# Neighbour maximum: VectorE takes a tile's first pair ahead of the next search, and PE a quad's second pair ahead of the transposes

## The chip, the cores and the metric

One core of a Trainium2 chip. The metric is the device time of one launch in microseconds, the median of the runs shown; lower is better. TensorE is called PE, VectorE DVE, ScalarE ACT, GpSimd POOL and SyncE SP, as in the profile.

## The reference

Four graph layers on 8192 nodes with 128 features each and one dense int32 adjacency matrix `adj` (8192 x 8192, symmetric, ones on the diagonal, some 0.4% of the entries set). The first layer takes, feature by feature, the maximum over a node's neighbours:

```python
mask = adj != 0
def body(_, mrows):
    vals = jnp.max(jnp.where(mrows[:, :, None], X[None, :, :], neg), axis=1)
    has_nbr = jnp.any(mrows, axis=1)
    return (None, jnp.where(has_nbr[:, None], vals, jnp.zeros((), X.dtype)))
_, out = lax.scan(body, None, mask.reshape(n // CHUNK, CHUNK, n))
...
x = _layernorm(x + _L0_gnn_ref(x, adj), axis=-1)
```

Three attention layers on the same mask follow, each with a residual and a layer norm. The change touches the first layer alone.

## The kernel before

`neighbour_max` walks the 64 tiles of 128 rows of `adj`. Four tiles make a quad. For each node it collects its neighbours in two ways and takes the maximum of both.

*The lone neighbours.* The columns of `adj` are seen in groups of 16. Where a group's first set bit, in a row, is handled as a "first", PE sums the rows of x that belong to it (`sum_pair`, L493 to L505: six matmuls, three bf16 parts of x for each of two column blocks), and VectorE takes the running maximum over the column blocks (`pair`, L592 to L602). A tile has eight such pairs, `step(0)` to `step(7)` on VectorE and `e` 0 to 7 on PE; they work on the quad before. A quad's 32 pairs end in `top`; `merge` (L616) folds its two halves, PE transposes the result (`turn_top`, L507) into a buffer that it shares with the transposes of adjacency rows, and VectorE takes it into the result (`take_top`, L621). The first pair of a quad is a copy (L600).

*The other neighbours.* VectorE searches the counts that PE made of the tile before (`tally`, L480) for the groups that hold more than one, sorts out up to 24 of them (the lines with `extracts` in VectorE's `phase`, L654 to L769) and writes their row numbers to `idx`. GpSimd gathers these rows of x into `ring` by indirect DMAs, one for each slot (`tile`, L362): six into the upper half of the first twelve slots, six into their lower half, then three and, where a count asks for them, more. VectorE takes the maximum over the ring (`larger`, `into`; the lines with `finishes`), for the tile three behind.

*The order of the work* is written out by hand, engine by engine, and held by semaphores:

- SP loads the next tile's rows in four pieces; each waits until PE has transposed the piece before it (L301 to L304).
- PE, for each tile and each `e` of eight (`phase`, L514): eight transposes of adjacency rows into `tp[e % 2]` (`turn`, L464), the two matmuls that prepare the next pair (`firsts_of`, L486), the sums of this pair (`sum_pair`), and from `e` = 2 on the counts (`count`). The sums have one buffer in PSUM: PE waits for `sums_used`, which VectorE's `pair` sends. At a quad's first tile (`tops`) PE also transposes the folded maximum behind the first pair, and before it transposes adjacency rows into that buffer again, at `e` = 1, it waits for `top_used`.
- ACT evacuates the transposes as signs (`stage`, L427) and PE's prepared pairs (`lone_pair`, L411), in turn; it also makes `opens` (L420), which the search needs, and issues the stores of the mask (L437).
- VectorE, at the start of a tile: the quad's `merge` if there is one, the ring's first maximum (L677, which sends `upper_free`), the search's first three instructions (L681 to L683), then `step(0)`, the quad's `take_top`, more of the ring, `step(1)`, the release of the counts' PSUM (L701, `cnt_used`), the ring's `into` (L703, `lower_free`), and so on through `step(7)`.
- GpSimd gathers for a tile when `idx_ready` and `upper_free` are there, goes on to the lower half with `lower_free`, and is paced by PE's transposes besides:

```python
                def follow(part):
                    if paced:
                        hold(pool, transposed, t * 8 + LATER * 8 + part)
...
                for part in range(2):
                    follow(part)
                    gather(k, HALF // 2 + 3 * part, 3, gathered)
                report()
                hold(pool, lower_free, t + 1)
                for part in range(3):
                    follow(2 + part)
                    gather(k, 2 * part, 2, gathered)
```

`LATER` is 2, so the last two of these gathers wait for the fourth block of transposes (`e` = 3) of the tile that PE is at.

Of the kernel before, what the change touches and what calls it, by code (L numbers as in the profile page):

```python
# [39 lines left out]
TC = CI // P  # L40
# [140 lines left out]
def neighbour_max(nc, x, adj, mask_t, x_ext, nm, deg, consts, constants):  # L181
# [14 lines left out]
    with ExitStack() as ctx:  # L196
# [209 lines left out]
        @block.scalar  # L406
        def _(act):
            act.sem_inc(evacuated, 2)
            act.wait_ge(opens_free, 1)

            def lone_pair(p, b):  # L411

                hold(act, first_made, p + 1)
                nc.scalar.activation(lone[:, b, :, :], first_ps[:, :, :], ACT.Relu, saturate=False).then_inc(lone_made, 1)  # L414

            def phase(t, q, k, turn=True, needs=True, pairs=None, quad=None):

                if 1 <= t <= T:
                    act.wait_ge(counted, t)
                    nc.scalar.activation(opens[:, :, 1:WPG], before, ACT.Relu, bias=top_bit[:, 0:1], scale=-TOP_BIT).then_inc(opens_made, 1)  # L420
                for e in range(8):
                    if turn:
                        if k == 0 and e == 0:
                            if quad > 0:
                                act.wait_ge(stage_out[q], quad * STORES * 16)
                        hold(act, transposed, t * 8 + e + 1)
                        nc.scalar.activation(stage[:, q, e * TRB:(e + 1) * TRB, k * P:(k + 1) * P],  # L427
                                             tp[e % 2][:, :, :].bitcast(U16), ACT.Sign, saturate=False).then_inc(evacuated, 1)
                    if e == NEED_AT and needs:
                        hold(act, need_summed, t - 1)  # L430
                        nc.scalar.activation(need_i[0:1, k % 2, :], need_ps, ACT.Copy).then_inc(need_in, 1)
                    if pairs is not None and e + 1 in pairs[1]:
                        lone_pair(pairs[0] + e + 1, (e + 1) % 2)
                    if e in STORE_AT and t >= TC:
                        store(t // TC - 1, k * len(STORE_AT) + STORE_AT.index(e))

            def store(quad, piece):  # L437

                if piece == 0:
                    act.wait_ge(evacuated, 2 + (quad + 1) * TC * 8)  # L440
                g = T // STORES
                rows = mask_t[quad, :, piece * g * CI:(piece + 1) * g * CI]
                act.dma_start(rows, stage[:, quad % 2, piece * g:(piece + 1) * g, :].rearrange("p a b -> p (a b)").bitcast(U8)).then_inc(stage_out[quad % 2], 16)

            for k in range(TC):
                phase(k, 0, k, needs=k >= 2, pairs=(-8, {8}) if k == TC - 1 else None, quad=0)
            for k in range(TC):
                phase(TC + k, 1, k, pairs=(8 * k, set(range(1, 9))), quad=0)
            for it in range(1, NC // 2):
                for q in range(2):  # L450
                    for k in range(TC):
                        phase((it * 2 + q) * TC + k, q, k, pairs=((it * 2 + q - 1) * 32 + 8 * k, set(range(1, 9))), quad=it)
            for k in range(TC):
                phase(T + k, 0, k, turn=False, needs=k < 2, pairs=((NC - 1) * 32 + 8 * k, set(range(1, 9 if k < TC - 1 else 8))))
            for q in range(2):
                act.wait_ge(stage_out[q], NC // 2 * STORES * 16)
            act.wait_ge(missed_shared, 1)
            nc.scalar.activation(flag[:, :], missed_all[:, :], ACT.Copy).then_inc(flag_ready, 1)

        @block.tensor  # L460
        def _(pe):
# [52 lines left out]
            def phase(t, q, k, turns=True, needs=True, quad=None, tops=True):  # L514

                for e in range(8):
                    if turns:
                        if e == NEED_AT + 1 and needs:
                            hold(pe, need_in, t - 1)
                        if e == 1 and k == 0 and quad is not None and tops:  # L520
                            hold(pe, top_used, quad)
                        turn(t, e)
                    if e == NEED_AT and needs:
                        if not turns and k == 0:
                            hold(pe, top_used, quad)
                        rows_in_need(t - 2, k, turns)
                    n = 8 * k + e
                    if quad is not None:
                        p = quad * 32 + n
                        if k == 0 and e == 0 and tops:  # L530
                            firsts_of(p + 1, 1 - q, n + 1)
                            sum_pair(p, n % 2, n)
                            hold(pe, evacuated, t * 8 + 2 if turns else T * 8 + 2)
                            turn_top(quad - 1)
                        else:
                            if n + 1 < 32:
                                firsts_of(p + 1, 1 - q, n + 1)
                            elif turns:
                                firsts_of(p + 1, q, 0)
                            sum_pair(p, n % 2, n, not turns)  # L540
                    elif k == TC - 1 and e == 7:
                        hold(pe, evacuated, t * 8 + 8 + 2)
                        for a in range(2):
                            last = nc.tensor.matmul(first_ps[:, a, :], firsts[:, :], stage[:, q, a, :], start=True, stop=True)
                        last.then_inc(first_made, 1)
                    if turns and e >= 2:
                        if e == 2:
                            hold(pe, cnt_used, t + 1)
                        hold(pe, evacuated, t * 8 + COUNT_AT[e][-1] + 1 + 2)
                        for block_ in COUNT_AT[e]:  # L550
                            last = count(q, k, block_)
                        if e == 7:
                            last.then_inc(counted, 1)
# [14 lines left out]
        def _(dve):  # L568
# [85 lines left out]
            def phase(t, k, extracts=True, finishes=True, quad=None, tops=True):  # L654
# [17 lines left out]

                if tops:
                    merge(quad - 1)
                if finishes:
                    hold(dve, gathered, (old + 1) * 16 * SIZES[0])
                    larger(0, 0, h // 2, h // 2).then_inc(upper_free, 1)  # L677
                if extracts:
                    hold(dve, counted, s + 1)
                    hold(dve, opens_made, s + 1)  # L680
                    steps.did(nc.vector.tensor_tensor(out=bits(by_group(high)), in0=bits(code_ps), in1=bits(opens[:, :, :]), op=ALU.bitwise_and))  # L681
                    side.did(nc.vector.tensor_scalar(junk, cnt, -1.0, 0.0, ALU.add, ALU.max))
                    side.did(nc.vector.tensor_reduce(deg[:, bass.ds(s, 1)], cnt, axis=AXX, op=ALU.add))  # L683
                if tops:
                    hold(dve, top_merged, quad)
                step(0)
                if tops:
                    take_top(quad - 1)
                if finishes:
# [1296 lines left out]
```

## Time and profile before

| | |
|---|---|
| median of 3 runs | 5450.86 us (5445.77 to 5473.49) |
| the profiled execution's own time | 5458.25 us |
| its span | 5456.5 us |
| DVE busy | 4324.0 us (79%) |
| PE busy | 4577.9 us (84%) |
| TensorE clock granted, mean | 0.924 of full speed |

The page divides the span by engines and instructions; the first 2250 us are the neighbour maximum, the rest are the three attention layers. In the timeline of an engine each row is: start and duration in us, engine, line, operation, what it writes and reads, count, and in brackets the idle time before it with what ended it ("remote" is a release that the profile can't put down to an instruction of the core, "issue" one that it can't put down to anything). The ends of matmuls are modelled.

### The profile page before, as it was taken

What the parts mean: (1) busy time and instruction counts of PE and PEld (TensorE: products, weight loads), DVE (VectorE), ACT (ScalarE), POOL (GpSimd) and SP (SyncE); (2) the same over time, 40 slices, a digit from 0 to 9 for tenths busy, and PEclk for the clock granted to TensorE, in tenths of its full rate; (3) what the DMA queues carried; (4) which work ended last, traced back from release to release, by engine and by line L of the source; (5) the groups of instructions that cost most, each with busy time, mean ns of one, the idle gap of its engine ahead of it and who ended that gap; (6) DMA issues with size and microseconds to landing.
All of it is one profiled execution on the core that took longest, in us unless ns stands there. A gap on an engine that the chain in (4) does not pass through costs nothing. (4 is left out here: it accounts for less than half of the span.)

```text
span 5456.5 us, 68136 instructions
## 1 busy us (share of the span) xinstructions
PE 4577.9 (84%) x22263; PEld 2176.4 (40%) x22263; DVE 4324.0 (79%) x7560; ACT 2209.8 (40%) x2430; POOL 1209.0 (22%) x1341
## 2 busy tenths in 40 slices
PE   4667776677767766679999999899999999999999
PEld 3333333333333333323443333454444445444444
DVE  6666676667667766778888888889999987999998
ACT  3444454445444444298888889410000001000000
POOL 5455444444444554200000000000000000000000
PEclk6888888888888988879999999999999999999999
DMA  7555555555555554232323333122222202212220
GB/s 271 186 189 186 187 198 171 186 187 195 185 177 190 195 176 163 94 127 106 126 108 127 112 115 117 51 113 85 73 81 83 81 8 98 104 69 96 77 95 15
DMA packets 181680, 709.72 MB, mean 130 GB/s; under 512 B 31152, under 2 KB 39856, under 8 KB 132208
## 3 DMA queue, kind: packets, MB, share of 16 engines
q1 hardware_dynamic: 110816, 566.01, 29.2%
q0 software_dynamic: 33744, 73.21, 4.2%
q10 hardware_dynamic: 36864, 67.13, 3.5%
q8 instruction: 157, 2.57, 0.2%
q14 instruction: 99, 0.81, 0.0%
HBM read 630.59 MB, written 79.82 MB: 130 GB/s over the span
## 5 line engine op out<-in xcount | busy, mean ns | idle before, releaser
L1744 PE MATMUL bank<-w,GX 128*128 128x512 f32 x4096 | 1768.3, 593 | 4.8 <-DVE w L1859 4.8
L1859 DVE SCALAR_TENSOR_TENSOR w<-q,E,m 128x512 f32<-128x512 f32 x2048 | 1472.5, 760 | 130.3 <-PE bank L1744 39.1
L353 POOL DMA_INDIRECT ring<-x_ext,idx x1051 | 1036.4, 986 | 1087.5 <-DVE X L614 331.5
L1744 PEld LDWEIGHTS bank<-w,GX 128*128 128x128 f32 x4096 | 777.7, 191 | 975.3 <-issue 975.2
L602 DVE TENSOR_TENSOR top<-top,sums 128x1024 f32<-128x1024 f32 x484 | 589.5, 1218 | 647.3 <-remote 377.9
L504 PE MATMUL sums<-lone,xs 128*128 128x512 fp8e4 x3000 | 844.6, 424 | 249.7 <-DVE top L602 173.9
L1194 PE MATMUL acc<-w,GX 128*128 128x512 f32 x2048 | 939.7, 605 | 66.0 <-DVE w L1452 62.8
L427 ACT ACTIVATE stage<-tp 128x1024 fp8e4<-128x1024 uint16 x512 | 524.0, 1025 | 1088.3 <-remote 641.6
L1452 DVE SCALAR_TENSOR_TENSOR w<-q,E,u 128x1024 f32<-128x1024 f32 x512 | 635.5, 1277 | 1.9 <-PE acc L1194 1.8
L504 PEld LDWEIGHTS sums<-lone,xs 128*128 128x128 bf16 x3000 | 292.6, 106 | 783.7 <-issue 580.1
L1194 PEld LDWEIGHTS acc<-w,GX 128*128 128x128 f32 x2048 | 372.0, 190 | 564.8 <-issue 413.0
L414 ACT ACTIVATE lone<-first_ps 128x1024 fp8e4<-128x1024 f32 x512 | 522.0, 1019 | 93.1 <-remote 42.2
L1225 ACT ACTIVATE above<-q,nd 128x1024 fp8e4<-128x1024 f32 x488 | 516.3, 1139 | 0.0
L1236 ACT ACTIVATE u<-ell,ndd 128x1024 fp8e4<-128x1024 f32 x448 | 477.8, 1139 | 44.0 <-DVE w L1452 43.8
L490 PE MATMUL first_ps<-stage,firsts 128*128 128x512 fp8e4 x1022 | 349.4, 428 | 165.1 <-ACT lone L414 137.9
L471 PE MATMUL tp<-ident_b,adjb 128*128 128x128 bf16 x4096 | 364.9, 238 | 130.7 <-issue 66.7
L1756 ACT ACTIVATE num<-bank 128x512 f32<-128x512 f32 x32 | 19.1, 597 | 1006.2 <-PE bank L1744 1006.2
L1709 POOL TENSOR_TENSOR lone_part<-mean_w,nohas 128x512 f32<-128x512 f32 x32 | 37.7, 1180 | 1583.8 <-DVEq L1817 1561.0
L471 PEld LDWEIGHTS tp<-ident_b,adjb 128*128 128x128 bf16 x4096 | 278.0, 107 | 182.4 <-issue 93.3
L483 PE MATMUL tally<-powers,stage 128*128 128x16 bf16 x4096 | 169.8, 171 | 149.6 <-ACT stage L427 114.7
L483 PEld LDWEIGHTS tally<-powers,stage 128*128 128x128 fp8e4 x4096 | 163.2, 99 | 262.2 <-ACT stage L427 146.7
L607 DVE TENSOR_TENSOR ring<-ring 128x128 f32<-128x128 f32 (+2 forms) x448 | 251.7, 562 | 5.7 <-DMA ring<-x_ext,idx 3.1
(248 smaller groups left out, 2964.2 us busy)
## 6 DMA issues: line engine op xcount, KB each, us to landing
adjb<-in_adj SPq DMA_DIRECT2D x256, 1024.0 KB
m<-mask_t SPq DMA_DIRECT2D x128, 1024.0 KB, 4.8
mask_t<-stage ACTq DMA_DIRECT2D x256, 256.0 KB
den_m<-mask_t SPq DMA_DIRECT2D x64, 1024.0 KB, 7.0
keep_m<-mask_t SPq DMA_DIRECT2D x64, 1024.0 KB, 4.9
ring<-x_ext,idx POOLq DMA_INDIRECT x1051
z<-row_scores SPq DMA_DIRECT2D x30, 256.0 KB, 4.6
xt_rows<-XT SPq DMA_DIRECT2D x8, 512.0 KB, 4.3
```

The source lines that it names most:

```text
L353: pool.indirect_dma_start(ring[:, s, :], None, x_ext, bass.IndirectOffsetOnAxis(ap=idx[:, k, s:s + 1], axis=0)).then_inc(done, 16)
L414: nc.scalar.activation(lone[:, b, :, :], first_ps[:, :, :], ACT.Relu, saturate=False).then_inc(lone_made, 1)
L427: nc.scalar.activation(stage[:, q, e * TRB:(e + 1) * TRB, k * P:(k + 1) * P], tp[e % 2][:, :, :].bitcast(U16), ACT.Sign, saturate=False).t ...
L471: last = nc.tensor.transpose(tp[e % 2][:, i, :], low_half[:, j // PW, j % PW:j % PW + P], ident_b[:, :])
L504: last = nc.tensor.matmul(out[:, a, :], xs[:, part_, 2 * n + a, :], lone[:, b, a, :], start=(part_ == 0), stop=(part_ == 2))
L602: nc.vector.tensor_tensor(out=top[:, :, :], in0=top[:, :, :], in1=sums, op=ALU.max).then_inc(sums_used, 1)
L1194: last = nc.tensor.matmul(acc[:, h, :], GX[:, j, :], w[:, n % WR1, h, :], start=(j == 0), stop=(j == T - 1))
L1225: nc.scalar.activation(above[:, n % AS, :, i, :], qb[:, c % 2, :, :], ACT.Sign, bias=nd[:, j:j + 1], scale=-1.0, saturate=False).then_inc( ...
L1236: nc.scalar.activation(u[:, n % US, :, i, :], ell[:, c % 2, :, :], ACT.Sign, bias=ndd[:, j:j + 1], saturate=False).then_inc(keeps_made, 1)
L1452: nc.vector.scalar_tensor_tensor(out=w[:, n % WR1, :, :], in0=qb[:, c % 2, :, :], scalar=E[:, j:j + 1], in1=u[:, n // GT % US, :, j % GT, ...
L1744: last = nc.tensor.matmul(acc[b][:, :], GX[:, j, :], w[:, j % WR, :], start=(j == 0), stop=(j == T - 1))
L1859: nc.vector.scalar_tensor_tensor(out=w[:, j % WR, :], in0=q, scalar=E[:, j:j + 1], in1=m[:, b, j, :], op0=ALU.max, op1=ALU.mult).then_inc( ...
```

## The change

VectorE's `step(0)`: in the first tile of a quad it moves up to stand behind the `merge`, ahead of the ring's first maximum and of the search's first instructions; in the other tiles it moves up past the search's first three instructions and stays behind the ring's maximum. PE, in the first tile of a quad and at `e` = 1: the transposes of adjacency rows, with their wait for `top_used`, move behind the next pair's `firsts_of` and this pair's `sum_pair`. ACT, in the same place: the evacuation of the prepared pair goes ahead of the evacuation of the transposes. No instruction is added or taken away.

```diff
@@ ACT, phase @@
                 for e in range(8):
+                    lone_first = turn and k == 0 and e == 1 and t >= 2 * TC
+                    if lone_first:
+                        lone_pair(pairs[0] + e + 1, (e + 1) % 2)
                     if turn:
...
-                    if pairs is not None and e + 1 in pairs[1]:
+                    if pairs is not None and e + 1 in pairs[1] and not lone_first:
                         lone_pair(pairs[0] + e + 1, (e + 1) % 2)
@@ PE, phase @@
                 for e in range(8):
-                    if turns:
+                    behind_top = e == 1 and k == 0 and quad is not None and tops
+                    if turns and not behind_top:
                         if e == NEED_AT + 1 and needs:
                             hold(pe, need_in, t - 1)
-                        if e == 1 and k == 0 and quad is not None and tops:
-                            hold(pe, top_used, quad)
                         turn(t, e)
...
+                    if turns and behind_top:
+                        hold(pe, top_used, quad)
+                        turn(t, e)
                     if turns and e >= 2:
@@ VectorE, phase @@
                 if tops:
                     merge(quad - 1)
+                    hold(dve, top_merged, quad)
+                    step(0)
                 if finishes:
                     hold(dve, gathered, (old + 1) * 16 * SIZES[0])
                     larger(0, 0, h // 2, h // 2).then_inc(upper_free, 1)
+                if not tops:
+                    step(0)
                 if extracts:
...
-                if tops:
-                    hold(dve, top_merged, quad)
-                step(0)
                 if tops:
                     take_top(quad - 1)
```

## Rows read from the trace of the kernel before

**Rows 1.** Busy time by stretch; columns as in its first line.
```profile
core 0: us, PE busy (x) PEld busy (x) DVE busy (x) ACT busy (x) POOL busy (x), PEclk, DMA share, GB/s
103.00:2250.00 2147.00, 1507.91 (x11882) 761.02 (x11879) 1473.86 (x3195) 992.97 (x1112) 1073.19 (x1180) 0.86 0.53 181
```
**Rows 2.** Line 602 in that stretch: DVE's idle time before it, us and times.
```profile
  remote: 382.5, 99
  PE sums L504: 220.9, 201
```
**Rows 3.** Timeline of DVE, an ordinary tile (first to sixth pair).
```profile
1024.64 0.95 DVE L607 TENSOR_TENSOR ring<-ring 128x768 f32<-128x768 f32 x1
1025.51 0.68 DVE L681 TENSOR_TENSOR keys<-tally,opens 128x512 int32<-128x512 int32 x1
...
1026.37 1.21 DVE L602 TENSOR_TENSOR top<-top,sums 128x1024 f32<-128x1024 f32 x1
1027.50 0.88 DVE L607 TENSOR_TENSOR ring<-ring 128x384 f32<-128x384 f32 x2
...
1029.22 1.22 DVE L602 TENSOR_TENSOR top<-top,sums 128x1024 f32<-128x1024 f32 x1 [0.71 <-PE sums L504]
...
1032.32 1.21 DVE L602 TENSOR_TENSOR top<-top,sums 128x1024 f32<-128x1024 f32 x1
...
1041.04 1.22 DVE L602 TENSOR_TENSOR top<-top,sums 128x1024 f32<-128x1024 f32 x1 [5.70 <-remote]
...
1046.55 1.22 DVE L602 TENSOR_TENSOR top<-top,sums 128x1024 f32<-128x1024 f32 x1 [2.54 <-PE sums L504]
...
1049.70 1.20 DVE L602 TENSOR_TENSOR top<-top,sums 128x1024 f32<-128x1024 f32 x1
```
**Rows 4.** Timeline of PE, the same tile.
```profile
1024.17 1.46 PE L504 MATMUL sums<-lone,xs 128*128 128x512 fp8e4 x6
...
1027.73 1.46 PE L504 MATMUL sums<-lone,xs 128*128 128x512 fp8e4 x6 [1.22 <-DVE top L602]
...
1030.59 1.46 PE L504 MATMUL sums<-lone,xs 128*128 128x512 fp8e4 x6 [0.32 <-DVE top L602]
...
1032.28 0.61 PE L471 MATMUL tp<-ident_b,adjb 128*128 128x128 bf16 x8
...
1033.68 1.46 PE L504 MATMUL sums<-lone,xs 128*128 128x512 fp8e4 x6 [0.36 <-issue]
...
1043.74 2.77 PE L504 MATMUL sums<-lone,xs 128*128 128x512 fp8e4 x6
```
**Rows 5.** Timeline of POOL, the same tile: first, tenth and eleventh gather.
```profile
1026.56 0.95 POOL L353 DMA_INDIRECT ring<-x_ext,idx  x1 [4.87 <-PE tp L471]
...
1038.36 0.95 POOL L353 DMA_INDIRECT ring<-x_ext,idx  x1 [0.30 <-issue]
1041.68 0.95 POOL L353 DMA_INDIRECT ring<-x_ext,idx  x1 [2.38 <-remote]
```
**Rows 6.** Timeline of ACT, the same tile.
```profile
1040.92 1.02 ACT L427 ACTIVATE stage<-tp 128x1024 fp8e4<-128x1024 uint16 x1 [9.28 <-remote]
...
1041.84 1.02 ACT L414 ACTIVATE lone<-first_ps 128x1024 fp8e4<-128x1024 f32 x1
```
**Rows 7.** Timeline of DVE, a quad's first tile: ring maximum, second and fifth pair.
```profile
781.85 0.95 DVE L607 TENSOR_TENSOR ring<-ring 128x768 f32<-128x768 f32 x1
...
789.15 1.22 DVE L602 TENSOR_TENSOR top<-top,sums 128x1024 f32<-128x1024 f32 x1 [2.83 <-PE sums L504]
...
802.20 1.22 DVE L602 TENSOR_TENSOR top<-top,sums 128x1024 f32<-128x1024 f32 x1 [0.84 <-PE sums L504]
```
**Rows 8.** Timeline of PE, the same quad's tile.
```profile
780.78 1.46 PE L504 MATMUL sums<-lone,xs 128*128 128x512 fp8e4 x6
...
785.45 1.03 PE L471 MATMUL tp<-ident_b,adjb 128*128 128x128 bf16 x8 [2.74 <-DVE X L625]
```
**Rows 9.** Timeline of DVE: a first pair whose sums come late.
```profile
1098.63 1.22 DVE L602 TENSOR_TENSOR top<-top,sums 128x1024 f32<-128x1024 f32 x1 [1.68 <-issue]
```

## The prediction

> **What bounds the kernel now.** I read the stages first, then the idle time of the instruction that the change moves, then one tile of each kind, engine by engine. The stage that the change touches, the neighbour maximum, takes 2147 of 5456 us [rows 1]; nothing outside it is edited, so all that can move is there. VectorE is busy for 1474 us of it and PE for 1508: neither fills it. VectorE's idle time stands mostly before one instruction, the pair's maximum: 382.5 us ended by "remote", 220.9 by PE's sums [rows 2]. A tile has eight pairs, and each is a ring of two: PE can make the next sums only when VectorE has taken the last ones, because they have one buffer.
>
> In an ordinary tile [rows 3, 4] the reader should see three things. First, the second pair (1029.22) waits 0.71 us for its sums, and PE's second sums start at 1027.73, 1.36 after the first pair's start: the ring is tight there, and this is what the change aims at. Second, the fourth sums are shown as done at 1033.68 + 1.46 = 1035.14, and yet VectorE takes them at 1041.04, after 5.70 us. Results of PE that the view shows as finished reach the other engines late. Third, this hold ends when GpSimd's run of gathers ends [rows 5]: ten of them, one each 1.25 us, from 1026.56 to 1038.36, and the eleventh only at 1041.68. Of the 60 tiles that still load adjacency rows behind the first four, 22 show this picture with 5.0 to 6.1 us before the fourth pair; 14 are the first tile of a quad; in most of the other 24 the first sums come late (1098.63, [rows 9]). I take the run of gathers as what holds PE's results back. The run starts 1.0 us after VectorE's first ring maximum is out (1024.64 to about 1025.6, [rows 3, 5]), because that frees the ring's upper half.
>
> So a tile's time is: the ring maximum, the gather run that it starts, and the pairs that remain behind that run. Time saved ahead of the run's end counts only if it lets PE hand over more before the hold begins.
>
> **Ordinary tiles.** Nothing is added; the first pair goes ahead of three instructions of the search, which take 1026.37 - 1025.51 = 0.86 [rows 3]. The first sums are done at 1024.17 + 1.46 = 1025.63 [rows 4], so the pair starts at 1025.65 in place of 1026.37. VectorE then has the pair (1027.50 - 1026.37 = 1.13), the 0.86, and the 1.0 that stood between 1027.50 and the wait: second pair at 1028.64, 0.58 sooner, and its sums, 0.72 sooner, are done by 1028.47. The wait of 0.71 is gone. What is queued behind the first pair on VectorE is the search; its first release, of the counts' PSUM, stands behind the second pair and comes 0.58 sooner too. The ring maximum keeps its place ahead of the pair, so GpSimd's run starts as before.
>
> Is the 0.58 worth anything? The third sums (done 1032.05) reached VectorE by 1032.32; the transposes behind them (done 1032.28 + 0.61 = 1032.89) did not come out until the run ended [rows 3, 4, 5]. The hold began between. With the change these transposes are done at 1032.31, on the early side, so I take them to come out. Two things follow. GpSimd's last two gathers wait for just these transposes (`follow`), so they join the run, which then ends 2 x 1.25 = 2.5 later, at about 1043.5. And ScalarE evacuates them in the hold, and the fourth sums have the time to come out within it, so the fifth pair is ready at 1043.5 in place of 1046.55. The sixth pair then needs two evacuations of ScalarE (0.92 from one to the next, [rows 6]), some 0.5 of PE's matmuls on the next pair, and sums at the low clock, 2.77 [rows 4]: 1043.5 + 1.84 + 0.5 + 2.77 = 1048.6 in place of 1049.70. That is -1.1 a tile, and 22 x -1.1 = **-24**. The bounds: 0 if the transposes stay in; +1.6 if they come out and the fourth sums do not (2.5 for the longer run, less 0.9 for an evacuation done meanwhile); -0.58 if the hold plays no part.
>
> **Tiles whose first sums come late** (24). VectorE waits for the sums anyway, with 1.68 idle [rows 9]; the 0.86 that it did in that wait now comes after the pair, into the wait of 0.71 before the second one: +0.15 each, **+4**; between 0 and +0.86, nearer the first as PE needs the same time for the second sums.
>
> **A quad's first tile** (14). Here the pair goes ahead of the ring maximum too, and PE makes the second sums (and ScalarE the evacuation that feeds the next) ahead of the transposes that wait for VectorE to take the quad's maximum. What it wins: PE stood 2.74 waiting for that, and VectorE 2.83 for the second sums [rows 7, 8]; both waits go. What it costs: the first sums are done at 780.78 + 1.46 = 782.24; pair 1.13 and ring maximum 0.87 follow, so the ring's upper half is free at 784.26 in place of 782.72, and GpSimd's run, with it the hold, starts 1.54 later. And since the second pair no longer comes late, the lower half is free before the first six gathers are out: the run isn't broken after six, as it was in this quad and six others. Priced by the ordinary tile: its fifth pair comes 1046.55 - 1025.6 = 20.95 after the ring maximum, 19.85 with the 1.1; 784.26 + 19.85 = 804.1 against 802.20 [rows 7], +1.9. The other seven quads had a longer run already and lose little, so I take half, +1.0: 14 x 1.0 = **+14**. Bounds: -2.83 (only the wait goes) and +3.0 (784.26 + 20.95 - 802.20).
>
> The order of ScalarE's two evacuations in that tile follows PE's and costs nothing by itself; it is covered while PE waits for VectorE. SP's loads wait for the transposes that are moved; in the quad's tile these follow VectorE's taking of the maximum (785.45 now, [rows 8]) about as before, and the next tile's rows have most of a tile to land.
>
> The sum: -24 + 4 + 14 = **-6 us**. Against the profiled execution's 5458.25 that is 5452; that execution stands 7.4 above the median of the runs, 5450.86, on which I put the forecast: **5445**. A measurement of this kernel can tell about 0.5%, 27 us, from no change: the forecast is "no change that can be told".
>
> **A rule against the reading.** By the rows PE's finished results wait for a run of gathers [rows 3, 4, 5]. The Trainium skill, "SBUF — State Buffer", section "Who interferes with whom", says that DMA does not contend with a compute engine and that PE and ACT never wait on anyone at the memory. By that rule the hold would not be the gathers' doing, and 0.58 in an ordinary tile would be won in full, as in the third rival; the sum would be -53. No row here shows a hold that ends while the run goes on in the ordinary tile, so I weigh it low.
>
> **The rivals.**
> 1. *Swallowed, and the quads pay* (slower). The transposes stay in, the fourth pair still comes at the run's end, and ordinary tiles gain 0. The quads' run starts 1.54 later and isn't broken: two thirds of +3.0, 14 x 2.0 = 28, and +4: +32, **5483**. For it: the picture repeats in 22 tiles, so the hold begins at much the same point of the work each time, and may begin with PE's counting matmuls just behind the third sums instead of at a time. Against it: the hold's start lies behind 1032.05. It decides from the point where the hold begins sooner than the transposes end.
> 2. *A longer run.* The transposes come out, the fourth sums do not: 22 x 1.6 = 35, quads at the full 3.0, 42, and 4: +81, **5532**.
> 3. *Carried through* (faster). The hold does not follow the ring maximum: 22 x -0.58 = -13, and the quads' wait goes without the later run, 14 x -2.83 = -40: -53, **5398**. For it: the quads' two waits are real. Against it: the run starts 1.0 after the ring maximum in both tiles.
>
> **How the numbers follow.** Forecast 0.42, rivals 0.27, 0.13 and 0.18. The forecast's own range is 5415 to 5475, the second term's and the quads' bounds in part. Faster by over 0.5% is below 5424, slower above 5478. Faster: 0.16 of the third rival and 0.09 of the forecast, 0.25. Slower: 0.16 of the first, 0.13 of the second and 0.01 of the forecast, 0.30. Same: 0.45. The range 5400 to 5515 leaves out about half of the third rival and most of the second.
>
> **What would show it.** Right: in ordinary tiles the first pair ahead of the search, no wait at the second, the fourth pair earlier than 15.4 after the ring maximum, a run of 12 gathers, and the fifth pair's 2.54 gone. At the quads: the ring maximum's end 1.5 later or more, the second pair without a wait, runs of ten or more. Wrong: a fourth pair still at 15.4 with a run of ten (rival 1), or at 17.9 (rival 2); runs that start at the same place in the quads; a tile shorter by 0.6 throughout (rival 3).

## The result, and the profile after

The changed kernel takes 5508.3 us in the median of 10 runs (5493.74 to 5523.94); the kernel before, run beside it, 5461.43 (10 runs). The ratio is 1.0088 [1.0072, 1.0104]: slower by 47 us. The profiled execution has a span of 5513.8 us, 57.3 longer than before; 50 of these lie in the neighbour maximum (its last row numbers are written at 2241.8 in place of 2190.4, the third tile's at 91.9 in place of 90.2). The forecast was 5445, "no change that can be told"; the measured time lies inside the stated range, and slower by more than the runs scatter.

The same stretch of the changed kernel, in the view of [rows 1], holds less work of every engine, at a lower granted clock:

```profile
103.00:2250.00 2147.00, 1494.15 (x11737) 747.24 (x11736) 1430.52 (x3152) 977.30 (x1095) 1044.96 (x1154) 0.84 0.53 179
```

The idle time before the pair's maximum there (beside [rows 2]):

```profile
  remote: 446.2, 98
  PE sums L507: 185.2, 165
  issue: 52.1, 57
```

The wait for PE's sums shrank by 36 us, as the change intends; the wait ended by "remote", which is the one behind the gather run, grew by 64. VectorE in the quad's first tile of [rows 7], in the changed kernel's timeline:

```profile
799.28 1.23 DVE L605 COPY top<-sums 128x1024 f32<-128x1024 f32 x1 [0.41 <-PE sums L507]
800.42 0.95 DVE L612 TENSOR_TENSOR ring<-ring 128x768 f32<-128x768 f32 x1
...
803.68 1.21 DVE L607 TENSOR_TENSOR top<-top,sums 128x1024 f32<-128x1024 f32 x1
...
809.51 1.22 DVE L607 TENSOR_TENSOR top<-top,sums 128x1024 f32<-128x1024 f32 x1 [2.68 <-remote]
...
816.88 1.22 DVE L607 TENSOR_TENSOR top<-top,sums 128x1024 f32<-128x1024 f32 x1 [4.34 <-remote]
...
822.10 1.22 DVE L607 TENSOR_TENSOR top<-top,sums 128x1024 f32<-128x1024 f32 x1 [2.24 <-PE sums L507]
```

PE and POOL in the same tile, two timelines of the changed kernel (beside [rows 8] and, of another tile, [rows 5]):

```profile
800.66 1.46 PE L507 MATMUL sums<-lone,xs 128*128 128x512 fp8e4 x6 [0.43 <-DVE top L605]
802.89 1.07 PE L474 MATMUL tp<-ident_b,adjb 128*128 128x128 bf16 x16 [0.78 <-DVE X L630]
```

```profile
802.35 0.95 POOL L353 DMA_INDIRECT ring<-x_ext,idx  x1 [6.86 <-DVE ring L612]
...
813.72 0.95 POOL L353 DMA_INDIRECT ring<-x_ext,idx  x1 [0.30 <-issue]
817.52 0.95 POOL L353 DMA_INDIRECT ring<-x_ext,idx  x1 [2.85 <-PE tp L474]
```

The reader is to see the bargain in five numbers. The waits of 2.83 before the second pair and of 2.74 before PE's transposes [rows 7, 8] are gone (none, and 0.78). But the ring's maximum stands behind the pair, its run of gathers begins at 802.35 and has ten in a row, and the third and fourth pair now wait 2.68 and 4.34 for results that PE shows as finished. From the ring maximum's end (next instruction at 801.29; 782.72 before) the fifth pair is 20.81 away, where it was 19.48; and the ring maximum itself ends 3.1 us behind the tile's row numbers in place of 1.5.

Measured from one tile's row numbers to the next tile's, the 14 quads' first tiles are 37.0 us longer in sum (2.6 each: this one 34.6 in place of 31.6), the 47 others 12.7 us together.

One of two kinds of ordinary tile of the changed kernel, VectorE and then ACT (beside [rows 3, 6]):

```profile
1465.77 0.95 DVE L612 TENSOR_TENSOR ring<-ring 128x768 f32<-128x768 f32 x1
1466.79 1.22 DVE L607 TENSOR_TENSOR top<-top,sums 128x1024 f32<-128x1024 f32 x1
1467.93 0.68 DVE L690 TENSOR_TENSOR keys<-tally,opens 128x512 int32<-128x512 int32 x1
...
1469.72 1.21 DVE L607 TENSOR_TENSOR top<-top,sums 128x1024 f32<-128x1024 f32 x1
...
1485.01 1.22 DVE L607 TENSOR_TENSOR top<-top,sums 128x1024 f32<-128x1024 f32 x1 [9.24 <-remote]
...
1489.13 1.22 DVE L607 TENSOR_TENSOR top<-top,sums 128x1024 f32<-128x1024 f32 x1 [1.29 <-PE sums L507]
```

```profile
1480.01 1.02 ACT L430 ACTIVATE stage<-tp 128x1024 fp8e4<-128x1024 uint16 x1 [7.94 <-remote]
...
1483.55 1.02 ACT L414 ACTIVATE lone<-first_ps 128x1024 fp8e4<-128x1024 f32 x1 [2.51 <-remote]
```

The first pair is ahead of the search, the second pair's wait is gone, and here the fourth transposes do come out during the hold (1480.01, 13.4 us after the ring's maximum); their two gathers join the run, which now has twelve. All this was forecast. But they come late in it, and the fourth pair waits 9.24 in place of 5.70.

Of the 18 ordinary tiles whose first three pairs don't wait (one more, whose gathers start late, is left out) nine are of this kind: fourth pair 17.5 to 18.3 us after the ring's maximum, and the tile 1.8 us longer than before in the mean. In the other nine the fourth transposes stay in until a run of ten is over, the fourth pair comes at 16.2, and the tile is 0.6 us shorter. One of these on VectorE, then the transposes on ACT, and the run's last gather and the next on POOL:

```profile
1712.84 0.95 DVE L612 TENSOR_TENSOR ring<-ring 128x768 f32<-128x768 f32 x1
...
1730.05 1.22 DVE L607 TENSOR_TENSOR top<-top,sums 128x1024 f32<-128x1024 f32 x1 [7.20 <-remote]
```

```profile
1728.54 1.02 ACT L430 ACTIVATE stage<-tp 128x1024 fp8e4<-128x1024 uint16 x1 [9.38 <-remote]
```

```profile
1726.53 0.95 POOL L353 DMA_INDIRECT ring<-x_ext,idx  x1 [0.30 <-issue]
1729.29 0.96 POOL L353 DMA_INDIRECT ring<-x_ext,idx  x1 [1.81 <-remote]
```

### The profile page after: what moved, and what is told of

It reads as the page before. It is cut to its first block and busy times, and to the rows that moved or that the text cites. A ratio compares the mean times of both kernels' runs of the same rounds, so it can differ in the third digit from the quotient of the medians.

```text
span 5513.8 us, 68136 instructions
## 1 busy us (share of the span) xinstructions
PE 4604.3 (84%) x22263; PEld 2180.1 (40%) x22263; DVE 4320.8 (78%) x7560; ACT 2211.4 (40%) x2430; POOL 1210.6 (22%) x1341
## 5 line engine op out<-in xcount | busy, mean ns | idle before, releaser
L507 PE MATMUL sums<-lone,xs 128*128 128x512 fp8e4 x3000 | 857.5, 429 | 260.9 <-DVE top L607 148.3
```

Of the source, the lines that this page charges most:

```text
L507: last = nc.tensor.matmul(out[:, a, :], xs[:, part_, 2 * n + a, :], lone[:, b, a, :], start=(part_ == 0), stop=(part_ == 2))
```

## The experiments

The change was first taken apart. All three kernels ran on one chip beside the kernel before (5447.34).

**e1_ring_first**: the whole change, but at the quads the ring's maximum stays ahead of the first pair.

```diff
                     merge(quad - 1)
-                    hold(dve, top_merged, quad)
-                    step(0)
                 if finishes:
                     hold(dve, gathered, (old + 1) * 16 * SIZES[0])
                     larger(0, 0, h // 2, h // 2).then_inc(upper_free, 1)
-                if not tops:
-                    step(0)
+                if tops:
+                    hold(dve, top_merged, quad)
+                step(0)
```

> The change with one thing undone: in a quad's first tile the ring's first maximum stands ahead of the first pair again, so GpSimd's gathers may start as early as before; PE's and ScalarE's new order and the move in the ordinary tiles stay. Theory (the quads pay because the gather run, and with it the hold on PE's results, starts 1.5 to 4 us later): the quads' 14 tiles lose most of their 37 us; the ring maximum ends 1.5 us after the row numbers are out, fourth pair about 15.5 after it, tile about 33 to 34 us in place of 36.9; total 5461 to 5475, within 0.3% of the kernel before. Rival (PE's new order is what costs: the transposes behind the sums come later): the quads stay at 36 to 37 us a tile and the total at about 5505.

Measured: 5425.11, ratio 0.9962 [0.995, 0.9973], 22 us faster than before. With one instruction back in its place the change wins on this chip: the late ring maximum is what costs. The expectation, level with before or up to 14 us above it, missed the win.

**e2_ordinary_only**: the kernel before with the ordinary tiles' move alone.

```diff
                     larger(0, 0, h // 2, h // 2).then_inc(upper_free, 1)
+                if not tops:
+                    step(0)
...
                 if tops:
                     hold(dve, top_merged, quad)
-                step(0)
+                    step(0)
```

> The kernel before with the move in the ordinary tiles alone: first pair ahead of the search's first three instructions, quads as before. Theory (the fourth block of transposes comes out, its two gathers join the run, the fourth sums do not come out): +13 us as the other 47 tiles show in the changed kernel, 5465 to 5480; runs of 12 gathers in some ten to twenty tiles and a fourth pair at 16 to 18.5 us after the ring maximum. Rival (the ordinary tiles win and the quads pay it all): -10 to -25 us, 5437 to 5450.

Measured: 5425.55, ratio 0.9955 [0.9938, 0.9972], -22 us. The theory written there fell; its rival, with the prediction's own term (-24), held on this chip.

**e3_quads_only**: the changed kernel with `step(0)` of the ordinary tiles back behind the search.

```diff
-                if not tops:
-                    step(0)
                 if extracts:
...
+                if not tops:
+                    step(0)
                 if tops:
                     take_top(quad - 1)
```

> The kernel before with the change in the quads' first tiles alone (VectorE, PE and ScalarE), ordinary tiles as before. Theory: the quads' tiles pay 35 to 40 us as in the changed kernel, 5495 to 5505. Rival (the two parts only cost together): within 10 us of before.

Measured: 5480.02, ratio 1.0061 [1.0045, 1.0077]: +33 us, or 2.3 for each quad: a little under the theory's 35 to 40, and far from the rival's 10.

**e4_half_gathers** tested the reading of the hold itself: the kernel before, and six of a tile's first twelve gathers left out, so that its maximum misses those rows.

```diff
-                    gather(k, HALF // 2 + 3 * part, 3, gathered)
+                    gather(k, HALF // 2 + 2 * part, 2 - part, gathered)
...
-                    gather(k, 2 * part, 2, gathered)
+                    gather(k, part, 1, gathered)
```

> The kernel before with six of the first twelve gathers of each tile left out (three of the upper half, three of the lower; the slots left out hold the lowest value, so the neighbour maximum misses those rows). Theory (PE's finished results are held for as long as a run of gathers goes on): the run is five or six gathers, ends about 8 us after the ring maximum, and the idle time before the third and fourth pair, 327 us in all, falls to under 100; the stage gets 150 to 300 us shorter. Rival by the rule that PE never waits on a DMA: the fourth pair still comes 15 us after the ring maximum, and the time changes by less than 30 us.

Measured: 5004.87 in one run, -442 us, more than the 150 to 300 expected. VectorE in an ordinary tile there (third and fourth pair):

```profile
1100.14 1.22 DVE L603 TENSOR_TENSOR top<-top,sums 128x1024 f32<-128x1024 f32 x1
1103.65 1.22 DVE L603 TENSOR_TENSOR top<-top,sums 128x1024 f32<-128x1024 f32 x1 [0.49 <-PE sums L504]
```

The wait before the fourth pair is 0.49 in place of 5.70 [rows 3], with the same matmuls and the same number of pairs: PE's results are held by the gathers. How much of the 442 us is the hold's own isn't shown: PE's granted clock in the stage is higher too, 0.97 in place of 0.86. **r8_after_half** did the same to the changed kernel.

> The changed kernel with six of the first twelve gathers of a tile left out (their slots hold a constant), as the kernel before had it at 5005 us. Theory (the change costs at the quads because their gather run, and with it the hold of PE's results, starts later and isn't broken; with runs of three there is no hold): the quads' tiles no longer than with half the gathers before, within 0.7 us each in the mean, and the kernel at 4985 to 5015 us. Rival (the new order in the quads costs by itself, gathers or not): quads +2 to +3 us each against it, 5035 to 5055 us.

Measured: 5027.86 in one run. The theory was right for the quads (28.5 us each, against 28.9 in e4) and its total was missed: the other tiles are 0.6 us longer than e4's. The two ran on different chips, so that 0.6 can't be put down to the move.

On a second chip the changed kernel was repeated, and PE's and ACT's new order was tried alone (VectorE as before).

> The changed kernel once more, beside the others of this set. Its ordinary part alone measured -24 us and its quad part alone +33 us against the same runs of the kernel before (5447), which adds up to +9, while the changed kernel itself stood 47 above its own runs of before. Theory A (the parts work against each other: the quads' late tiles also spoil what the ordinary tiles win): again 0.7 to 1.0% slower than before, 35 to 55 us. Theory B (the parts add up, and the first figure was a matter of that set of runs): -5 to +20 us.

Measured: 5507.34 against 5458.02, ratio 1.0085 [1.0069, 1.0102]. It looked like the theory of parts that spoil each other: +47 and +49, where the parts alone add up to +11 (-22 and +33). The last set, below, decided otherwise.

> The kernel before with the quads' new order on PE and ACT alone; VectorE's order is that of before. Theory (only VectorE's late ring maximum costs at the quads; the order on PE and ACT costs nothing and takes away a wait that the gather run swallows): -10 to +8 us against before, the quads' tiles within +-0.6 us each in the mean, ring maximum 1.5 us behind the row numbers as before. Rival (the second sums coming early is what joins the run's two halves into ten gathers, and that alone costs): the quads +1.5 to +2.5 us each, +20 to +35 us.

Measured: 5466.30, ratio 1.0013 [1.0, 1.0025], the quads' tiles -0.3 us each. PE's and ACT's order costs next to nothing (+8 us here); VectorE's is what costs.

**t9_search_first** asked whether the time of the ring's maximum counts, or the pair's place: e1 with the search's first three instructions ahead of the quad's ring maximum.

> The kernel of e1 (ring maximum ahead of the first pair at the quads; 22 us faster than before) with one thing moved: at a quad's first tile the search's first three instructions, 0.86 us and what they wait for, stand ahead of the ring's maximum, which so comes 0.9 to 1.1 us later, as in the changed kernel it comes 1.6 to 4 us later; the first pair stays behind it. Theory (what costs is the time at which the quad's gather run starts, whatever stands ahead of it): 15 to 45 us slower than e1's 5425, so 5440 to 5470 by the same runs of before, the quads +1 us each or more and the ordinary tiles' win smaller. Rival (it is the first pair's place ahead of the ring's maximum, not the time): within 8 us of e1.

Measured: 5436.20 against 5446.05, ratio 0.9979 [0.9964, 0.9995]. That is 12 us above e1 in the difference to before, 0.5 us a quad in the profile, between the two expectations and on another chip than e1: inconclusive.

**Where the missing 40 us were.** In the changed kernel the ordinary tiles did not win. Those whose first three pairs come without a wait take their fourth pair 17.1 us after the ring's maximum in the mean (16.2 to 18.3), in e1 and e2 15.2 (13.9 to 17.4); before, where the second pair still waits, 15.5. And it was so in a tile ahead of the first changed quad, where the programs issue the same instructions: ACT takes its fourth transposes 14.7 us after the ring's maximum in the changed kernel, and 11.1 in e1. So first the place in the program was moved: sixteen more fills on VectorE ahead of the first tile, in the changed kernel and in e1 (sixteen such lines), or, in the changed kernel, sixteen more warming matmuls on PE behind the stage.

```diff
             steps.do(nc.vector.memset(ones[:, :], 1.0))
+            steps.do(nc.vector.memset(ones[:, :], 1.0))
...
-WARM_UP = 20
+WARM_UP = 36
```

> The changed kernel with sixteen more fills of a small constant on VectorE ahead of the first tile; everything behind them is the same, but lies sixteen and more instructions further on in VectorE's program. Theory (the ordinary tiles' loss belongs to where the built program lies): their fourth pair comes 13.9 to 16.7 us after the ring's maximum as in e1, and the kernel at 5455 to 5480 us, only the quads' part left. Rival (it belongs to the order of the instructions): fourth pair at 16.2 to 18.3 again and 5495 to 5515 us.

Measured: 5508.15 against 5468.51, ratio 1.0074 [1.0057, 1.009]; mean of the fourth pair 17.3 us. Nothing moved.

> The same sixteen fills in e1 (ring maximum first, 22 us faster than before). Theory (place of the program): may go either way, 5425 to 5470 us, with the ordinary tiles' fourth pair in one class or the other throughout. Rival (order of the instructions): 5418 to 5435 us, fourth pair at 13.9 to 16.7.

Measured: 5466.58, ratio 0.9998 [0.9985, 1.001]; fourth pair 17.2. e1's win was gone, but this was also another chip.

> The changed kernel with sixteen more warming matmuls on PE in the stages behind the neighbour maximum, so that PE's program changes behind the stage and nothing changes inside it; they cost under 10 us a stage by themselves. Theory (place of the program): as for the shifted kernel, but only if PE's program is what counts: 5455 to 5490 us. Rival: 5495 to 5530 us, the stage's tiles as in the changed kernel.

Measured: 5513.36, ratio 1.008 [1.0061, 1.0099]; fourth pair 17.05. So the changed kernel and e1 were run once more as they were, side by side on the chip of r5.

> The changed kernel a third time, now beside e1 on one chip. Theory (the chip decides when the ordinary tiles' held results come out): its ordinary tiles' fourth pair falls into the same class as e1's here, early (mean about 15.2 us after the ring's maximum) or late (about 17.1); the two kernels then differ by the quads alone, 25 to 40 us; if early, the changed kernel is 5 to 20 us above before, if late, 40 to 50. Rival (the kernel decides): fourth pair late (17.1) here and early (15.2) in e1, 65 to 75 us between the two.

> e1 a second time, beside the changed kernel. Theory (the chip decides): the same class as the changed kernel here; against before -25 to -15 us if early, -8 to +10 if late. Rival (the kernel decides): early, -25 to -15 us, with the changed kernel late.

Measured: 5510.67 and 5468.91 against 5466.61, ratios 1.0081 [1.0066, 1.0097] and 1.0002 [0.999, 1.0014]; fourth pair 17.2 and 16.8. The kernel does not decide it: e1, unedited, wins 22 us on one chip and nothing on this one. That it is the chip, and nothing else in which two sets of runs differ, is not shown: e1 ran once on each. One ordinary tile, the same in both runs of e1: ring maximum and fourth pair on VectorE, and the fifth block of transposes on PE, the one behind the fourth sums, first where it won,

```profile
1381.14 0.95 DVE L612 TENSOR_TENSOR ring<-ring 128x768 f32<-128x768 f32 x1
...
1395.93 1.22 DVE L607 TENSOR_TENSOR top<-top,sums 128x1024 f32<-128x1024 f32 x1 [4.80 <-remote]
```

```profile
1390.93 0.61 PE L474 MATMUL tp<-ident_b,adjb 128*128 128x128 bf16 x8
```

then where it did not:

```profile
1405.52 0.95 DVE L612 TENSOR_TENSOR ring<-ring 128x768 f32<-128x768 f32 x1
...
1424.77 1.22 DVE L607 TENSOR_TENSOR top<-top,sums 128x1024 f32<-128x1024 f32 x1 [9.26 <-remote]
```

```profile
1413.82 1.46 PE L507 MATMUL sums<-lone,xs 128*128 128x512 fp8e4 x6 [0.26 <-issue]
1415.11 0.35 PE L486 MATMUL tally<-powers,stage 128*128 128x16 bf16 x8
1415.31 0.38 PE L474 MATMUL tp<-ident_b,adjb 128*128 128x128 bf16 x4
1416.15 0.34 PE L474 MATMUL tp<-ident_b,adjb 128*128 128x128 bf16 x3 [0.46 <-issue]
1416.88 0.22 PE L474 MATMUL tp<-ident_b,adjb 128*128 128x128 bf16 x1 [0.38 <-issue]
```

PE's eight transposes go in one row in the first and stutter in the second. I read this as a hold that begins a few tenths of a microsecond sooner in the instruction stream there; no run tests it. The fourth sums, shown as done at 1415.28, are taken at 1424.77. In the first the fourth pair is taken at 1395.93, while the run of twelve gathers goes on to its last at 1397.31: a run does not hold everything until its end. The second tile is the late kind, which five of 16 such tiles are in that run of e1; in the other 11 the fourth transposes stay in until a run of ten is over, and the fourth pair comes at 16.2. The Trainium skill, "Perfetto Trace Analysis", section "Summary: the profiler window per engine type", says that the end of a TensorE instruction is an estimate and that the propagation of its semaphore is not in the profile. The trace agrees that this part is hidden: from 1417.10 to 1423.68 PE has no row, and nothing shows where the fourth sums are in these 9.5 us.

With e1 and the changed kernel on one chip, the late ring maximum alone costs 42 us by the medians, 3.0 a quad. The two profiled executions are 28 us apart, and there the quads' tiles differ by 28.9, 2.1 each. The quad of [rows 7] in the two, last pair of the tile before, ring maximum and fifth pair, first the changed kernel, then e1:

```profile
791.67 1.22 DVE L607 TENSOR_TENSOR top<-top,sums 128x1024 f32<-128x1024 f32 x1 [0.20 <-PE sums L507]
...
795.74 0.95 DVE L612 TENSOR_TENSOR ring<-ring 128x768 f32<-128x768 f32 x1
...
817.32 1.22 DVE L607 TENSOR_TENSOR top<-top,sums 128x1024 f32<-128x1024 f32 x1 [2.17 <-PE sums L507]
```

```profile
783.97 1.22 DVE L607 TENSOR_TENSOR top<-top,sums 128x1024 f32<-128x1024 f32 x1 [0.20 <-PE sums L507]
...
786.41 0.95 DVE L612 TENSOR_TENSOR ring<-ring 128x768 f32<-128x768 f32 x1
...
807.42 1.22 DVE L607 TENSOR_TENSOR top<-top,sums 128x1024 f32<-128x1024 f32 x1 [1.29 <-PE sums L507]
```

Ring maximum 4.07 and 2.44 us behind that pair, 1.63 apart; fifth pair 25.65 and 23.45, 2.20 apart.

**Breaking the run.** If a long run holds PE's results, the gathers should be spread. All twelve are made in the next five kernels; only `follow`'s offsets change, here for the last of them:

```diff
-                    follow(part)
+                    follow((0, 1)[part])
...
-                    follow(2 + part)
+                    follow((4, 6, 7)[part])
```

> The kernel before with its gathers paced otherwise: the second three of the upper half wait for the fourth block of transposes, and the three twos of the lower half for the fifth, sixth and seventh, so that no more than three gathers follow each other without a pause. All twelve are still made. Theory (PE's results are held while a long run of gathers goes on, and a run of three holds nothing): the wait before the fourth pair in ordinary tiles falls from 5.7 us to under 1.5, and the kernel to 5250 to 5380 us. Rival (the gathers' sum counts, however they are spread; or the later end of the gathers delays the maximum over the ring and the next tile): 5440 to 5520 us.

Offsets (0, 4) and (5, 6, 7) on the kernel before: 5409.59, ratio 0.9898 [0.988, 0.9917], between the theory's range and the rival's. In it the third to sixth pair wait 15 us in sum over all tiles in place of 424, but the first two wait 281 in place of 119, and 179 us (3 before) now stand before the search's first instruction, most of them ended by ACT's `opens`. The runs did not stay at three either: in one tile seven gathers follow each other from 1682.99 to 1691.48. I put the new waits down to the gathers' later end; that was not tested.

> The change's ordinary part alone (5425, 22 us faster than before), and the gathers paced otherwise: six at once as before, then the three twos behind the fourth, fifth and sixth block of transposes, so that the run is broken after six and yet ends no later than the twelve of now. Theory (a run of six holds PE's results little): the wait before the fourth pair falls from 5.5 to under 2 us, the stage's tiles lose 1 to 2 us each, and the kernel comes to 5330 to 5390 us. Rival (the sum of the gathers counts, or their later end delays the maximum over the ring, as in the run paced 3, 3, 2, 2, 2): 5405 to 5440 us.

Offsets (0, 1) and (4, 5, 6) on e2: 5372.38, ratio 0.9869 [0.9845, 0.9893], within the theory. VectorE's fourth to sixth pair in an ordinary tile, and POOL's seventh and fifteenth gather:

```profile
1345.15 1.22 DVE L602 TENSOR_TENSOR top<-top,sums 128x1024 f32<-128x1024 f32 x1 [0.67 <-PE sums L504]
...
1348.96 1.22 DVE L602 TENSOR_TENSOR top<-top,sums 128x1024 f32<-128x1024 f32 x1 [0.84 <-PE sums L504]
...
1358.56 1.22 DVE L602 TENSOR_TENSOR top<-top,sums 128x1024 f32<-128x1024 f32 x1 [6.25 <-remote]
```

```profile
1345.78 0.94 POOL L353 DMA_INDIRECT ring<-x_ext,idx  x1 [1.68 <-PE tp L471]
...
1355.92 0.94 POOL L353 DMA_INDIRECT ring<-x_ext,idx  x1 [0.30 <-issue]
```

The wait has moved with the run: nine gathers in a row from 1345.78 to 1355.92, and now it is the sixth pair that waits.

> As the one before, but with three at once, three behind the third block of transposes, and then the twos behind the fourth, fifth and sixth. Theory: no hold at all while the gathers end by some 18 us after the ring's maximum: 5320 to 5390 us, waits before the third and fourth pair under 1 us. Rival (the end of the gathers bounds the tile, as in the run paced 3, 3, 2, 2, 2 that came to 5410): 5400 to 5430 us with the idle time before the first two pairs.

Offsets (0, 3) and (4, 5, 6) on e2: 5400.95, ratio 0.9912 [0.9887, 0.9937]: the rival's time, but not for the rival's reason; the sixth and seventh pair wait 346 us in sum, behind a second run of nine or eleven.

> The changed kernel with the pacing of the run before it. Theory (its quads cost only because the hold starts later behind a late ring maximum; no long run, no cost): within 15 us of the run before it. Rival (the late ring maximum costs by itself, as the gathers end later): 25 to 50 us above it.

The same offsets on the changed kernel: 5396.97, ratio 0.9908 [0.9894, 0.9923], 4 us below the run before it on the same chip. Where the run is broken the change's quads cost nothing: the theory held.

> The ordinary part alone with six gathers at once, then two behind the fourth, two behind the sixth and two behind the seventh block of transposes (the run before that did best, 5372, had fourth, fifth and sixth, and there the wait went to the sixth and seventh pair, behind a second run of nine or more). Theory (every run over six holds): the second run is broken too, the waits before the sixth and seventh pair fall by half, 5330 to 5365 us. Rival (the gathers now end too late for the next tile's first pairs): 5370 to 5410 us.

Offsets (0, 1) and (4, 6, 7) on e2: 5305.90, ratio 0.9697 [0.9678, 0.9717]. It beats the theory's range and both kernels, 163 us below before on the same chip. The eighth pair is the one that still waits in an ordinary tile, behind the last five gathers in a row:

```profile
1559.20 1.20 DVE L602 TENSOR_TENSOR top<-top,sums 128x1024 f32<-128x1024 f32 x1
...
1574.96 1.22 DVE L602 TENSOR_TENSOR top<-top,sums 128x1024 f32<-128x1024 f32 x1 [3.51 <-remote]
```

VectorE's idle time before each of a tile's eight pairs, in us over the whole stage, summed from the rows of each profile (r7's 179 us before the search are not in it):

```
                    1st   2nd   3rd   4th   5th   6th   7th   8th
before               43    76   154   172    82    16    18    99
changed              64     6   133   270   105    11    29    94
r7   3, 3, 2, 2, 2  123   158     7     2     5     1    36    85
t10  6, 2, 2, 2      23    28    29    38    59   114   194   100
u16  6, 2, 2, 2 later 55   67    59    15    16     8    16   256
e4   half            17    69     1    31    10     1    13    85
```

## Why the prediction was wrong, step by step

Differences of tiles are taken against the one trace of the kernel before, whose chip is not on record; where two kernels of one chip are compared, it is said.

- **The bound.** Right in the main: without six gathers the wait goes (e4), where their run is shifted it shifts (t10, u16), and the run starts 1.0 us after the ring's maximum in the changed kernel too. Too strong in one point: in e1's tile the fourth pair came before the run's end.
- **The quads' term** is the step that failed most, in its size: +14 was taken, and the quads' tiles of the changed kernel are 37 to 39 us longer in the profiles (v17: 39.2). What the late ring maximum alone costs is 33 (e3's medians), 29 (between v17 and v18 in the profiles) or 42 (between their medians): two to three times the term, up to its upper bound, 14 x 3.0. Three things in it went wrong. "The other seven quads had a longer run already and lose little": they lost 2.3 us each in the mean, against 3.0 of the seven whose run had been broken. The fifth pair was priced at 19.85 after the ring's maximum, with the ordinary tiles' gain; it came at 21.0 in the mean, the figure without it. And the 1.54 by which the ring's maximum would come later is right only where the first sums are there in time (1.63 in seven quads of the changed kernel's profile); in the others the first pair waits, and the ring's maximum behind it. Its end comes 3.1 to 5.6 us behind the row numbers, 3.9 in the mean, in place of 1.5. That queueing, a wait put ahead of a release, was priced for one tile only.
- **The ordinary term**, -24, failed where the whole change was timed: the 47 tiles that aren't a quad's first differ from before by +12.7 us in sum in the first profile and by -2.1 in v17. The step that failed is "the fourth sums have the time to come out within it". Of the changed kernel's 18 tiles whose first three pairs don't wait, nine have the second rival's picture and lose 16 us in sum, and nine keep the transposes in and win 5; the bounds, +1.6 and between 0 and -0.58 a tile, are near these two. Tried alone on another chip the term measured -22, and e2's trace shows the forecast's picture: transposes out at 11.0 in most such tiles, a run of twelve, the fourth pair at 15.2 in the mean, though the fifth at 19.3 and not 17.9. The total was met there in part by luck: about half of what e2's tiles win lies in those whose first sums come late, where the forecast had a loss. That one kernel would do both was not foreseen.
- **The late-sums term**, +4, can't be told: its tiles differ by -2 us in sum in the changed kernel's first profile and by -22 in e2's.
- **ACT's and PE's order**, costed at nothing: right, r6 is within 0.25% of before.
- **The sum.** 0 + 39 + 4 gives +43; measured +44 to +49 on three sets. As the 39 is read from those same profiles, this shows where the time is and no more. The forecast's "no change" fails by the quads' term and by the ordinary one. Of the rivals the first is nearest, +32, with its quads' price; its mechanism for ordinary tiles (transposes stay in) is what half of them show, though with the fourth pair at 16.2 and not 15.4.
- **The rule weighed.** The Trainium skill, "SBUF — State Buffer", section "Who interferes with whom", says that DMA never contends with a compute engine. By that rule the hold would be independent of the gathers. e4, t10 and u16 differ: without six gathers the fourth pair's wait is 0.49 us in place of 5.70, and with their run shifted in t10 it is the sixth pair that waits 6.25. The measurement decides; by which path the gathers hold PE's results was not tested.

## What to carry to other kernels

An instruction that releases another engine's work belongs ahead of one that may wait, where that work bounds the tile, however small the wait looks in one tile: here 2.4 us of lateness in the mean, at 14 places, took more than the removed waits gave. With the run broken (t12 against t11) the same order cost nothing. Before a wait is removed, ask what the time would have been waiting for next; here it was the end of a gather run, and pacing that run, with the ordinary tiles' move, was worth 163 us, where reordering around it was worth at most 22. Where parts of a change are timed apart, time them on one chip with the whole.

## What the hardware showed unexpectedly

PE's finished results come late while GpSimd issues a long run of indirect gathers, one each 1.25 us. The fourth pair's wait is 5.70 us with ten in a row and 0.49 with three and three; with six, a pause and nine it is 0.67, and the sixth pair waits 6.25. The sets of runs differ in this hold: the same kernel's fourth pair comes 15.2 us after the ring's maximum in one and 16.8 in another (t9, in a third, has 16.1), and the kernel before takes 5447 and 5446 us in two sets, 5458 to 5469 in the three others. Why is open. That it is the chip is likely and not shown: it rests on five sets of runs on four chips, and the one chip that was used twice gave the changed kernel the same ratio both times (1.0085 and 1.0081).
